# Causal masks of the row maxima on VectorE, one transposition a quad, and a new order of fills in the second attention

### Which function is being tuned?

```python
latent_bll = jnp.einsum('bld,dc->blc', x_bld, Wkv_down)
k_blhd = jnp.einsum('blc,chk->blhk', latent_bll, Wk_up)
v_blhd = jnp.einsum('blc,chk->blhk', latent_bll, Wv_up)
attn = jnp.einsum('bqhd,bkhd->bhqk', q_blhd, k_blhd) / jnp.sqrt(jnp.asarray(HD, dtype=x_bld.dtype))
attn = jax.nn.softmax(jnp.where(mask, attn, neg_inf), axis=-1)   # mask: key <= query
y_blhd = jnp.einsum('bhqk,bkhd->bqhd', attn, v_blhd)
return jnp.einsum('bqhd,hdo->bqo', y_blhd, Wout)
```

### What was edited?

- The product that adds the mask to a maxima piece is gone; VectorE adds a mask row and reduces in one instruction, which writes its sum back to PSUM. Maxima are no longer negated there; the copy after the transposition multiplies by -1.
- From quad 1 on, the four heads' maxima lie in one tile and are transposed once a quad. One-hot weights are now a column of the identity broadcast along the free axis, not a stored tile.
- Fills are dealt singly between the parts of a step (a bank of scores, a segment of weigh) in proportion to columns, and end two steps before the quad does.
- GpSimd also adds the fifth group, so that den has no products of its own for it except in the last quad; den moves from step 4 to step 7. ScalarE waits for the sum of the quad before at the fifth group.
- Batch 0's normalization goes to GpSimd; its rows, logits and tallies go to the last quad.

```diff
-                least_t = sb2("least_t", [P, 2, HG, P], BF16)
+                least_t = sb2("least_t", [P, 2, P], BF16)
+                least_t_1st = sb2("least_t_1st", [P, HG, P], BF16)
...
+                mask_row = sb2("mask_row", [P, 512], BF16)
...
-                SUMS = sum(len(g) for g in groups[1:-1])
+                SUMS = sum(len(g) for g in groups[1:])
+                SUMS_LAST = sum(len(g) for g in groups[1:-1])
...
+                def least_of(head):
+
+                    n, h = divmod(head, HG)
+                    return least_1st[:, h % 2, 0:NS] if n == 0 else least[:, n % 2, h * LD:h * LD + NS]
+
+                def shift_of(n, h, i):
+
+                    row, source = (i, least_t_1st[:, h, :]) if n == 0 else (h * LD + i, least_t[:, n % 2, :])
+                    return ident_b[:, row:row + 1].broadcast_to((P, P)), source
...
+                def parts(n, st):
+
+                    g, h = divmod(st, HG)
+                    found = [2 * min(512, width[g] - bank * 512) for bank in range((width[g] + 511) // 512)]
+                    if h == 1 and (n or g):
+                        found += [4 * k for _, _, k, _ in segments((g - 1) % NG)]
+                    return found
...
+                    cost = [(st, p, cols) for st in range(begin, STEPS) for p, cols in enumerate(parts(n, st))]
+                    total = sum(cols for st, _, cols in cost if st < STEPS - 2)
+                    past = 0
+                    for st, p, cols in cost:
+                        lo, past = past, min(past + cols, total)
+                        lo, hi = (len(todo) * at // total for at in (lo, past))
+                        due[n, st, p] = todo[lo:hi]
+                    if n and n - 1 < LAST:
+                        due[n, HG + 3, 0].insert(0, ("den", n - 1, 0))
+                    if n < LAST:
+                        due[n, STEPS - 1, 0].append(("turns", n + 1, 0))
...
+                    due[LAST, 1 + 4 * c, 0].append(("rows", c, 0))
+                    due[LAST, 2 + 4 * c, 0].append(("logits", c, 0))
+                    due[LAST, 4 + 4 * c, 0].append(("tally", c, 0))
...
-                                           start=True, stop=not done)
-                            if done:
-                                mm = pe.matmul(dst_s[:, wd - P:wd], ident_b, mask_qk, start=False, stop=True)
+                                           start=True, stop=True)
...
+                        elif kind == "turns":
+                            pe.wait_ge(s_least, HG * which + HG)
                             mm = pe.transpose(psum[:, bank, 0:P], least[:, which % 2, :], ident)
...
-                            for i in range(NS // 2, NS):
+                            for i in range(NS // 2, NS if which == LAST else NS // 2):
...
-                                    mm = pe.matmul(dst_s[:, i * P - lo:(i + 1) * P - lo], sel[:, i, :],
-                                                   least_t[:, n % 2, h, :], start=False,
+                                    one_row, least_rows = shift_of(n, h, i)
+                                    mm = pe.matmul(dst_s[:, i * P - lo:(i + 1) * P - lo], one_row, least_rows, start=False,
...
+                            if n >= 1 and g == NG - 1:
+                                act.wait_ge(s_sum, SUMS * n)
...
-                            dve.tensor_reduce(dst_m, psum[:, bank, 0:wd], AX.X, ALU.max, negate=True
-                                              ).then_inc(s_taken, 1)
...
+                            scored = psum[:, bank, 0:wd]
+                            if c + wd == (i + 1) * P:
+                                ins = dve.tensor_tensor_reduce(scored, scored, mask_row[:, 512 - wd:512], 1.0, -3.0e38,
+                                                               ALU.add, ALU.max, dst_m)
+                            else:
+                                ins = dve.tensor_reduce(dst_m, scored, AX.X, ALU.max)
+                            ins.then_inc(s_taken, 1)
...
+                            dve.tensor_scalar(least_t[:, which % 2, :], psum[:, bank, 0:P], -1.0, None, ALU.mult).then_inc(s_taken, 1)
...
-                        for g in range(1, NG - 1):
+                        for g in range(1, NG):
...
-                        if G < n <= G + CB:
-                            norm.root(pool, n - G - 1)
+                            if g == 1 and G < n <= G + CB:
+                                norm.root(pool, n - G - 1)
+                                norm.apply(pool, n - G - 1)
```

More of the change, by code:

```diff
@@ L1029, in maxima @@
                             order += [("piece", head, k) for k in range(AHEAD)]
-                        if head and (n < NQ or h == 0):
+                        if n == 0 and h:
+                            order.append(("turn", head - 1, 0))
+                        elif n == 1 and h == 0:
                             order.append(("turn", head - 1, 0))
@@ L1042, in attend1, with segments @@
                 due[0, HG - 2] = opening[marks[-1]:] + rest[:after]
+                def segments(g):
+                    found, at = [], 0
+                    for j in groups[g]:
+                        for lo in range(j * P, S, P):
+                            if lo == j * P or lo == 512:
+                                k = (512 if lo < 512 else S) - lo
+                                found.append((j, lo, k, at))
+                                at += k
+                    return found
[4 more added lines that the diff above has]
+                        found += [4 * k for _, _, k, _ in segments((g - 1) % NG)]
+                    return found
+                due = {(n, st, 0): todo for (n, st), todo in due.items()}
                 for n in range(NQ):
                     todo, begin = (rest[after:], HG - 1) if n == 0 else (maxima(n + 1), 0)
[L1045 to L1050, removed]
+                    cost = [(st, p, cols) for st in range(begin, STEPS) for p, cols in enumerate(parts(n, st))]
[9 more added lines that the diff above has]
+                        due[n, STEPS - 1, 0].append(("turns", n + 1, 0))
                 aside = {}
@@ L1053, in attend1 @@
                     for t in range(KB):
[L1054 to L1058, removed]
+                        due[G + 1 + c, 1 + 2 * t, 0].append(("out", c * KB + t, 0))
+                    due[LAST, 1 + 4 * c, 0].append(("rows", c, 0))
+                    due[LAST, 2 + 4 * c, 0].append(("logits", c, 0))
+                    due[LAST, 4 + 4 * c, 0].append(("tally", c, 0))
                 for g in range(1, NG - 1):
-                    aside[LAST, HG * (g + 1) + 1] = ("sum", g)
-                due[NQ, 0] = [("den", LAST, 0), ("rows", 2, 0), ("logits", 2, 0), ("rows", 3, 0), ("tally", 2, 0),
-                              ("logits", 3, 0), ("tally", 3, 0)]
+                    aside[LAST, HG * (g + 1) + 1, 99] = g
+                due[NQ, 0, 0] = [("den", LAST, 0), ("rows", 2, 0), ("logits", 2, 0), ("rows", 3, 0), ("tally", 2, 0),
+                                 ("logits", 3, 0), ("tally", 3, 0)]
                 place = {entry: at for at, entry in enumerate(e for key in sorted(due) for e in due[key])}
@@ L1077, in step_no @@
                     return STEPS * n + HG * g + h
[L1079 to L1088, removed]
                 def queries_in(n):
@@ L1222, in fill @@
                             else:
-                                pe.wait_ge(s_sum_dve, SUMS)
+                                pe.wait_ge(s_sum_dve, SUMS_LAST)
                             base, last = home(which, 0), home(which, NG - 1)
@@ L1227, in fill @@
                                     mm = pe.matmul(psum[h * LD:(h + 1) * LD, bank, 0:P], nth_k[:, i, :],
-                                                   base[:, h, i * P:(i + 1) * P], start=(i == 0), stop=False,
-                                                   skip_group_check=True)
-                            for i in range(NS // 2, NS):
+                                                   base[:, h, i * P:(i + 1) * P], start=(i == 0),
+                                                   stop=(which < LAST and i == NS - 1), skip_group_check=True)
+                            for i in range(NS // 2, NS if which == LAST else NS // 2):
                                 for h in range(HG):
@@ L1254, in score @@
                         if bank == 0 and g == 0:
-                            pe.wait_ge(s_taken, place["turn", HG * n + h, 0] + 1)
+                            pe.wait_ge(s_taken, place[("turns", n, 0) if n else ("turn", h, 0)] + 1)
                         keys, at = n // G * S, 0
@@ L1276, in score, with weigh @@
                             mm.then_inc(s_sc, 1)
[L1278 to L1285, removed]
-                        ex = home(n, g)
[L1287 to L1292, removed]
+                    def weigh(n, g, seg):
+                        if seg == 0:
+                            pe.wait_ge(s_ex, step_no(n, g, HG))
+                            if g == 0:
```

(53 more changed lines are left out.)

17 lines of the change are left out of this document (9 added, 8 removed).

### What does the profiler show before the change?

How to read it: one execution, slowest core, us unless ns; L and a number is a source line. 1 busy time by engine, 2 the same in 40 slices (tenths; PEclk the granted TensorE clock), 3 DMA queues, 4 the chain that set the end, 5 groups by cost and what they waited for, 6 DMA issues and landing times. The chain is left out here.

```text
span 695.0 us, 14306 instructions
## 1 busy us (share of the span) xinstructions
PE 590.6 (85%) x5599; PEld 409.5 (59%) x5599; DVE 415.3 (60%) x1244; ACT 274.0 (39%) x505; POOL 324.1 (47%) x191
## 2 busy tenths in 40 slices
PE   5978659945988999999999999998997997629994
PEld 4757658822444556565555566664664766528884
DVE  1788656714556766566666676566564374545764
ACT  2444145512322444444444444344143261016662
POOL 0011056720560781956929579097089010124774
PEclk9999659978787999999999999999999799558998
DMA  9901121125620021030210302100100144100110
GB/s 237 265 17 32 46 54 38 49 72 150 152 97 26 1 61 36 2 76 21 61 36 2 89 8 62 36 1 17 35 2 0 31 143 139 48 13 24 40 38 13
DMA packets 41767, 39.48 MB, mean 57 GB/s; under 512 B 8526, under 2 KB 32474, under 8 KB 41702
## 3 DMA queue, kind: packets, MB, share of 16 engines
q1 hardware_dynamic: 38484, 33.55, 18.4%
q0 software_dynamic: 2496, 4.14, 2.2%
q10 hardware_dynamic: 722, 0.89, 0.4%
HBM read 29.12 MB, written 10.43 MB: 57 GB/s over the span
## 5 line engine op out<-in xcount | busy, mean ns | idle before, releaser
L1452 DVE TENSOR_REDUCE a_halves<-psum 128x1 f32<-128x512 f32 (+3 forms) x256 | 143.6, 586 | 41.0 <-PE psum L1212 35.9
L1212 PE MATMUL psum<-a_lat,a_q 128*128 128x512 f16 (+3 forms) x384 | 125.6, 341 | 25.8 <-DVE a_halves L1452 10.9
L1265 PE MATMUL psum<-a_q,a_lat 128*128 128x512 f16 (+3 forms) x384 | 122.5, 333 | 2.1 <-DVE a_least_t L1458 1.4
L1269 PE MATMUL psum<-a_least_t,a_sel 128*128 128x128 bf16 x1152 | 124.2, 223 | 0.0
L1269 PEld LDWEIGHTS psum<-a_least_t,a_sel 128*128 128x128 bf16 x1152 | 95.9, 100 | 36.2 <-issue 3.0
L1412 ACT ACTIVATE w<-psum 128x1024 f32<-128x1024 f32 x64 | 65.4, 1024 | 115.7 <-PE psum L1273 92.9
L1577 POOL TENSOR_TENSOR in_room<-in_room,w 128x3584 f32<-128x3584 f32 (+3 forms) x16 | 72.6, 4537 | 76.3 <-ACT w L1412 75.7
L1452 DVE TENSOR_REDUCE a_least<-psum 128x1 f32<-128x128 f32 (+3 forms) x128 | 62.0, 489 | 57.9 <-PE psum L1215 57.9
L1212 PEld LDWEIGHTS psum<-a_lat,a_q 128*128 128x128 f16 x384 | 38.0, 99 | 79.4 <-DVE a_halves L1452 31.6
L722 POOL DMA_INDIRECT row_bufs<-rows,f_idx_in x39 | 40.4, 1035 | 63.8 <-DVE f_idx_in L896 54.7
L1215 PE MATMUL psum<-cb 128*128 128x128 bf16 x256 | 57.5, 225 | 0.0
(11 more groups left out here) (189 smaller groups left out, 1072.5 us busy)
## 6 DMA issues: line engine op xcount, KB each, us to landing
a_q<-q_parts SPq DMA_DIRECT2D x32, 256.0 KB, 5.0
a_rden_all<-recips SPq DMA_DIRECT2D x32, 128.0 KB, 2.8
w<-in_w1a SPq DMA_DIRECT2D x1, 2048.0 KB
w<-in_w2a SPq DMA_DIRECT2D x8, 256.0 KB
q_parts<-y_t SPq DMA_DIRECT2D x4, 512.0 KB, 3.5
w<-in_w1b SPq DMA_DIRECT2D x1, 2048.0 KB
w<-in_w2b SPq DMA_DIRECT2D x8, 256.0 KB
q_parts<-y_t SPq DMA_DIRECT2D x4, 384.0 KB, 7.2
```

The lines of the kernel that those rows point to most:

```text
L1212: mm = pe.matmul(dst_s, q[:, n % NB, h, i * P:(i + 1) * P], lat[:, cols:cols + wd], start=True, stop=not done)
L1265: pe.matmul(dst_s, lat[:, keys + j * P:keys + (j + 1) * P], q[:, n % NB, h, lo:lo + k], start=True, stop=False)
L1269: mm = pe.matmul(dst_s[:, i * P - lo:(i + 1) * P - lo], sel[:, i, :], least_t[:, n % 2, h, :], start=False, stop=not diagonal and (i + 1) ...
L1452: dve.tensor_reduce(dst_m, psum[:, bank, 0:wd], AX.X, ALU.max, negate=True).then_inc(s_taken, 1)
```

### What were the times without the change?

| | TensorE | VectorE | ScalarE | GpSimd | clock |
|---|---|---|---|---|---|
| whole span, busy us | 590.6 (85%) | 415.3 (60%) | 274.0 (39%) | 324.1 (47%) | 0.906 |
| 300 to 340 us, busy us | 38.83 | 25.28 | 17.97 | 26.49 | 1.00 |
| 380 to 420 us, busy us | 38.91 | 25.16 | 17.48 | 26.57 | 1.00 |
| 500 to 540 us, busy us | 33.43 | 23.47 | 14.57 | 30.72 | 1.00 |
| 540 to 560 us, busy us | 19.88 | 6.09 | 8.12 | 1.55 | 0.74 |

### What was expected?

TensorE was taken to set the pace, with GpSimd limiting quads to 39.3 us. Regular quads save 16 us, the opening 3, two irregular intervals 6 and 17, the last quad lengthens: together about 40, giving 656 us (641 to 676).

### Faster or slower?

The kernel now needs 3.1% less time.

The changed kernel takes 674.13 us (median) against 695.85 us for the kernel before on the same chip: a ratio of 0.9686, 95% interval 0.9631 to 0.974. The profiled execution took 673.82 us, its span is 672.0 us.

What follows compares the result with a forecast made beforehand.

Steps and rivals of the forecast that it cites:

- The prediction's step that this would end: Start of the last quad: TensorE's 4.25 us stand for normalized rows goes, with normalization on GpSimd and routing a quad later.
- 3.4 us of products that leave TensorE: Second attention: mask products, turns and denominator products leave TensorE, 27 us in all, about 3.4 us a quad.
- a limit from GpSimd: Regular quads: GpSimd has 34 us of work, the sum of denominators waits for it, so no quad falls below 39.3 us.
- a mask product: Maxima on TensorE: each mask product costs 0.06 us, and the 256 that go make 15 us.
- the sums of denominators: The last group's sixteen products in each sum leave TensorE: 1.1 us, seven times, 8 us.
- The transpositions of the maxima (turns): On TensorE a turn costs 0.19 us and 21 of 32 disappear: 4 us.
- The irregular intervals: Batch 0's 47.7 and 60.5 us fall to about 41 and 43, saving 6 and 17; last quad 36 to 38.
- The way to slower: Maxima on VectorE: masked reduction takes twice the plain 687 ns, some 41 us a quad, time about 702 us; slower 0.05.

### Why the prediction's time held, near the upper end of its range

The kernel was forecast at 656 us (641 to 676) and takes 674.1 us: faster, as foreseen, by 21.7 us where 39 were expected. That it lies in the range is in part luck: 4.2 us of the difference between the two traces lie ahead of the second attention's first exponential and behind its last output copy, where the forecast booked nothing, and the end of the range is 2 us away.

**The main cause of the gain** is that TensorE has less to do in every quad. A regular quad, one without batch 0's output, normalization or routing, takes 41.03 us from output copy to output copy in place of 43.03. With the products that add the causal mask to the scores of the maxima alone put back on TensorE it takes 42.34 us, and with the sums of the fifth group of exponentials alone put back there, from GpSimd, 41.91 us. Between the first exponential and the last copy the traces differ by 18.8 us. The first quad and the four intervals after it give 9.2 us of them. The three last intervals give 9.6 us, and there too it is work: TensorE is busy 119.95 us in place of 129.46 and idle 13.3 us before and after. Part of that is the clock: before, 13.6 us of TensorE's work ran at the lower of its two levels (granted clock 0.50 from 488.82 to 492.24 and from 540.02 to 550.26 us), after, 6.4 us (0.50 from 514.16 to 527.82 us, and idle for 7.3 us of these). A product of 512 columns takes 0.43 us there from start to start against 0.22 us at the full clock, so that an estimate from these numbers is 3.6 us for the clock and some 6 us for the work that left.

**What the gain hangs on** is the new place of batch 0's normalization and routing. With both put back alone, all else changed, the kernel takes 692.0 us against 692.1 us before (ratio 0.9992), and the three last intervals sum to 151.2 us in place of 133.2. With the routing alone put back they sum to 142.2 us: 9.0 us come from where the routing stands, 8.9 us from normalizing on GpSimd ahead of its later additions. But this is more a loss avoided than the source of the gain. Before, TensorE stood 4.25 us for normalized rows at the start of the last quad, and 3.14 us at the start of the one before it, behind VectorE, which had waited for the normalization's root from GpSimd:

```profile
483.71 0.39 PE L1212 MATMUL psum<-a_lat,a_q 128*128 128x512 f16 x1 [3.14 <-DVE a_halves L1452]
```

The prediction's step that this would end was right, but in the changed kernel one new stand of 7.29 us came in its place. With the normalization put back the stands were 8.80 and 10.88 us, longer than before the change, since the fifth group's 4.5 us on GpSimd came ahead of the root and the quads were 2.0 us shorter: 6.5 us together, where the stand in the last quad grew by 6.6 (no run separates the two). So the parts aren't additive: the new work on GpSimd would have eaten the quads' gain without the new place. No run put the new place alone into the kernel before, so what it is worth there, with its share in the clock's 3.6 us, stays open.

**The regular quads** were forecast at 39.3 us, from 3.4 us of products that leave TensorE and a limit from GpSimd, and came to 41.03. Two of the three terms of the 3.4 us were about right: a mask product costs 0.056 us, 1.8 us a quad, of which 1.3 us are left net by the run with the masks back; the sums of denominators lost 0.9 us of the 1.1 predicted. Two things took the rest, and the limit wasn't there:

- The transpositions of the maxima (turns) were the wrong term: 4 us were booked for 21 fewer, 0.5 us a quad. Read from the traces, the one turn that is left costs more than the four did: 0.53 us pass in front of it and 0.77 us from it to the next score, since its round trip over VectorE lies at the end of the quad where nothing fills it; four turns in the middle of a quad had cost 0.63 us with what followed. No run put the four turns back.
- The prediction gave no price to dealing the products for the next maxima (fills) singly between the segments in which exponentials are multiplied by values (weighing). Weighing so takes 9.28 us a quad against 8.44, and a fill of 128 columns there takes 0.16 us against 0.06. The dealing pays all the same: with the weighing whole and the fills behind it, a quad takes 42.44 us, because the products for the maxima then wait for VectorE (12.37 against 9.84 us a quad). The Trainium skill, "TensorEngine Tiling (Array Packing)", section "Key Properties", says that changing the tiling mode drains TensorE; that fits the longer fills between products of 128*32 and 128*128, though no run here separates a drain from another cost of the change.
- GpSimd's load, which the prediction took as the floor of a quad, isn't it: with 4.5 us of it taken away the regular quads got longer, to 41.91 us, by the products that TensorE took over. VectorE isn't it either: with no masks on either engine, some 5 us less of VectorE's work a quad, a quad takes 40.84 us.

**The irregular intervals**, the last three between output copies, were forecast at 41, 43 and 36 to 38 us and came to 45.9, 47.0 and 40.4. In the first two, the prediction counted batch 0's output products as idle time that would go. They are work: 3.9 and 4.0 us of TensorE in the first before and after, 3.9 and 3.0 us in the second. In the last, the prediction didn't see that VectorE would stand behind GpSimd: 7.29 us of TensorE before the first tally (a product of the routing), with its clock at half for 13.7 us. With the routing moved behind GpSimd's last addition VectorE's operations take 0.19 us again, but TensorE then stands 3.82 us for that addition and the kernel takes 672.4 us, the same within the noise. With the fifth group back on TensorE the last interval falls by 4.8 us and the regular quads pay for it: 674.9 us. But GpSimd's new work isn't the whole reason: with the masks or the whole weighing put back, the fifth group stays on GpSimd and the last interval is 35.0 and 36.4 us. There one small operation of VectorE takes 0.19 us which takes 3.46 us in the changed kernel, though in each of these traces it starts within 0.01 us of a GpSimd addition. Some 5 us of this interval hang on which of the two comes first, which the rows read before the change couldn't tell.

**The way to slower**, a masked reduction that takes twice the time, didn't come: 702 ns at 512 columns and 142 ns to read its accumulator, against 687 ns for the plain reduction.

### What carries over to other kernels?

Work moved to an engine with slack still delays what stands behind it on that engine's queue. Look for the short operation that another engine waits for (here a root and four normalizations for the router) and put it ahead of the long ones before you add to them: here that was 8.9 us. When you ask where a gain came from, add up busy and idle time before and after as well as putting parts back: a part that costs 18 us to undo may have done no more than prevent a loss. A transposition's product costs less than its round trip (here 0.19 us against 0.77): fewer turns are only a gain where other work covers the way over the second engine. When fills are spread to feed a slower engine, price the breaks that they make in other work, and test them whole against split, since either may win.

### What did the runs show of the hardware?

Small VectorE operations of the routing with two inputs in SBUF waited for the end of a long GpSimd operation in SBUF: `pick`, of 128x32, took 4.38 us behind an addition of 4.49 us, 3.08 us behind the end of another, and 0.19 us with GpSimd idle. A reduction of 128x32 with one input (`top`) took 0.19 us in the middle of a GpSimd addition of 5.61 us, and the masked reductions of 512 columns, with one input in PSUM and one in SBUF, kept to 0.69 to 0.73 us throughout. The Trainium skill, "SBUF — State Buffer", section "Who interferes with whom", states it: "A DVE instruction with two SBUF inputs contends with a GpSimd instruction that reads SBUF". The trace agrees: the held operations end within 0.05 us of the addition that they met. Which of the two is held goes by hundredths of a microsecond: `cand`, of the same form, starting within 0.01 us of an addition, took 3.46 us in the changed kernel and 0.19 us with the mask products put back on TensorE.

The reduction that also writes its result back to PSUM is two instructions on VectorE, of 702 and 142 ns at 512 columns, and 296 and 142 ns at 128, where the plain one takes about 0.28 us. The one-hot weights read as a broadcast column of the identity loaded in 99 ns, as the stored tile did.
